# Expert layer: the matmuls of four experts take turns, one strip of output partitions after the other

## The chip, the cores and the metric

The kernel runs on one core of a Trainium2 chip. The metric is the device time of one execution in microseconds (us). The engines are TensorE (PE; its weight loads are shown apart, as PEld), VectorE (DVE), ScalarE (ACT), GpSimd (POOL) and SyncE (SP), which here issues the transfers.

## The reference, cut to what matters

The program is one layer of a perceiver on 128 tokens of width 256: cross-attention to 12544 context rows, a linear self-attention, and a layer of 16 experts of which each token uses one. The change touches the expert layer alone:

```python
gate_logits = tokens.astype(jnp.float32) @ gate_w.T
combine_weights, sec_mask = _top1_router(gate_logits, capacity)      # capacity 10
dispatch = jnp.einsum('sec,sd->ecd', sec_mask.astype(tokens.dtype), tokens)
h = jax.nn.gelu(jnp.einsum('ecd,edf->ecf', dispatch, w1))            # w1: 16 x 256 x 1024
expert_out = jnp.einsum('ecf,efd->ecd', h, w2)                       # w2: 16 x 1024 x 256
out = jnp.einsum('sec,ecd->sd', combine_weights.astype(tokens.dtype), expert_out)
```

## The kernel before

Most of the time goes into the cross-attention, a loop over the context in chunks. The expert layer comes last, and its code lies in the functions `up`, `turn_hidden`, `down` and `combine` of TensorE's program, with the counterparts `square_hidden` on ScalarE (L618) and `inner`, `gelu` and `take_y` on VectorE (L909 to L922).

An expert has room for 10 tokens and is given 32 places (`CS`). So four experts (`QE`) fill the 128 partitions of a bank of accumulators: expert j of a group writes partitions 32j to 32j+31, a strip. There are four groups (`NQ`), q = 0 to 3.

- `up(q)` multiplies the tokens sent to each of the four experts with its w1: two halves of 512 columns, each the sum of two matmuls (k = 0, 1) over 128 of the 256 input rows. That is 16 matmuls. The result is in `bank[q % 2]`.
- ScalarE squares it, VectorE forms the inner polynomial, ScalarE takes the tanh, VectorE multiplies: the GELU, in two halves.
- `turn_hidden(q)` transposes the eight blocks of 128 columns, and ScalarE copies them to `hT` (L634).
- `down(q)` multiplies with w2: for each expert eight matmuls (t = 0 to 7) of 256 columns that add up in its strip of bank 6. That is 32 matmuls. VectorE copies the result to `y` (L922).
- `combine(q)` weighs `y` back to the tokens and adds it up in bank 7.

TensorE's order is written out: up(0), four transposes of the combine weights (L1212), and then for each q up(q + 1), turn_hidden(q), combine(q - 1), down(q), where they exist. At the end come combine(3), VectorE's addition of the layer's input (L931) and the store (L429).

The weights arrive in units of 1 MB, one for an expert's w1 or w2, in the order in which TensorE uses them: w1 of group 0, w1 of group 1, w2 of group 0, w1 of group 2, w2 of group 1, and so on. There is room for 19 of the 32 units; 7 lie in `early`, 8 in `late_mem`, one each in `Wo_sb`, `bd`, `Pall` and `WT`. `next_unit` makes TensorE wait for a unit's transfer. The last matmul that reads a unit raises `unit_used`, and SyncE then issues the transfer of a later unit into its place (L408):

```python
for n in range(UNITS, len(units)):
    sp.wait_ge(unit_used, n - UNITS + 1)
    load_unit(n)
```

ScalarE and VectorE wait for the same count: `square_hidden(q)` for the last expert of up(q), `take_y(q)` for the last expert of down(q). All matmuls of TensorE's program are issued by the helper `mm` and so have its line, L936; transposes have lines of their own.

Of the kernel before, what the change touches and what calls it, by code (L numbers as in the profile page):

```python
# [15 lines left out]
D = 256  # L16
KH = D // P
# [6 lines left out]
BANK = 512  # L24
# [26 lines left out]
FT = FF // P  # L51
CAP = 10
CS = 32
QE = P // CS
# [15 lines left out]
def perceiver_layer(nc, x, ctx_in, Wq, Wk, Wv, Wo, W_qkv, proj, W_out, b_out, gate_w, w1, w2, out):  # L70
# [6 lines left out]
    with ExitStack() as ctx:  # L77
# [3 lines left out]
        def sem(name):  # L81
            return ctx.enter_context(nc.semaphore(name))
# [3 lines left out]
        def bk(i, n=BANK):  # L86
            return bank[i // 2][:, i % 2, 0:n]
# [122 lines left out]
        hT = kp[1].rearrange("p (t n) -> p t n", t=FT)  # L210
# [95 lines left out]
        unit_used = sem("unit_used")  # L306
# [24 lines left out]
        def skip_first(eng, semaphore, count):  # L331

            if not isinstance(count, int) or count > 0:
                eng.wait_ge(semaphore, count)
# [599 lines left out]
        def _(pe):  # L934
            def mm(out_, lhsT, rhs, start=True, stop=True):
                return pe.matmul(out_, lhsT, rhs, start=start, stop=stop, skip_group_check=True)  # L936
# [3 lines left out]
            for g in range(4):  # L940
                for j in range(2 * g, 2 * g + 2):
                    for k in range(KH):
                        ins = pe.transpose(bk(g)[:, (j % 2 * KH + k) * P:(j % 2 * KH + k + 1) * P],  # L943
                                           Wk_sb[:, k, j * P:(j + 1) * P], ident[:, :])
# [11 lines left out]
            for j in range(HP):  # L956
                for k in range(KH):
                    ins = mm(bk(4 + j // 4)[:, j % 4 * P:(j % 4 + 1) * P], Wq_sb[:, k, j * P:(j + 1) * P],
                             xnT[:, k, :], k == 0, k == KH - 1)
# [29 lines left out]
            for r in (0, DH):  # L989
                if r:  # L990
                    pe.wait_ge(A_even, 1)
                for k in range(KH):
                    for g in range(NG):
                        for h in range(g * GH + r // DH, (g + 1) * GH, 2):
                            ins = mm(bk(k * NG + g)[:, h % GH * P:(h % GH + 1) * P],
                                     WkT[r:r + DH, h // 2, k * P:(k + 1) * P], qT[r:r + DH, h // 2, :])
# [6 lines left out]
            for n in range(3):  # L1003
                pe.wait_ge(A_ready, n + 1)
                for m in range(4 * n, 4 * n + 4):
                    ins = pe.transpose(bk(n)[:, m % 4 * P:(m % 4 + 1) * P],  # L1006
                                       Wqkv_sb[m % 6][:, m // 6 * P:(m // 6 + 1) * P], ident[:, :])
                ins.then_inc(wT_ps, 1)
            pe.wait_ge(A_ready, 4)
            for k in range(KH):  # L1010
                for r in range(2):
                    ins = pe.transpose(bk(3)[:, (k * 2 + r) * P:(k * 2 + r + 1) * P],
                                       Wout_sb[r][:, k * P:(k + 1) * P], ident[:, :])
            ins.then_inc(wT_ps, 1)
            pe.wait_ge(A_ready, 5)
            for k in range(KH):
                ins = pe.transpose(bk(4)[:, k * NE:(k + 1) * NE], gate_sb[:, k * P:(k + 1) * P], ident[0:NE, 0:NE])
# [84 lines left out]
            for j in range(HP):  # L1102
                if j % 4 == 0:
                    pe.wait_ge(O_ready, j // 4 + 1)
                ins = pe.transpose(bk(j // 4)[:, j % 4 * P:(j % 4 + 1) * P], O[:, j * P:(j + 1) * P], ident[:, :])  # L1105
                if j % 4 == 3:
                    ins.then_inc(OT_ps, 1)
            for j in range(HP):
                if j % 4 == 0:
                    pe.wait_ge(OT_ready, j // 4 + 1)  # L1110
                ins = mm(bk(2, D), OT[:, j, :], Wo_sb[:, j, :], j == 0, j == HP - 1)
# [3 lines left out]
            for j in range(4):  # L1115
                for k in range(KH):
                    ins = mm(bk(4)[:, j * P:(j + 1) * P], WqkvT[:, k, j * P:(j + 1) * P], xnT[:, k, :], k == 0, k == KH - 1)
            ins.then_inc(qkv_ps, 1)
            for k in range(KH):
                ins = mm(bk(5, D), xnT[:, k, :], WqkvT[:, k, 2 * D:3 * D], k == 0, k == KH - 1)  # L1120
# [4 lines left out]
            for n in range(4):  # L1125
                for h in range(4 * n, 4 * n + 4):
                    ins = mm(bk(4 + n)[:, h % 4 * P:(h % 4 + 1) * P], bd[:, h // 8, h % 8 * F:(h % 8 + 1) * F],
                             qkT[:, h // 8, :])
                ins.then_inc(feat_ps, 1)
            for h in range(H):  # L1130
                if h % 4 == 0:
                    pe.wait_ge(feat_ready, h // 4 + 1)
                ins = mm(bk(0)[:, h * (HD + 1):(h + 1) * (HD + 1)], kp[h // 8][:, h % 8 * F:(h % 8 + 1) * F],
                         va[:, h, 0:HD + 1])
# [3 lines left out]
            for h in range(H):  # L1138
                ins = mm(bk(1)[:, h * (HD + 1):(h + 1) * (HD + 1)], qp[h // 8][:, h % 8 * P:(h % 8 + 1) * P],
                         kv[:, h, 0:HD + 1])  # L1140
            ins.then_inc(at_ps, 1)
            pe.wait_ge(at_ready, 1)
            for k in range(KH):
                ins = pe.transpose(bk(2)[:, k * P:(k + 1) * P], xn[:, k * P:(k + 1) * P], ident[:, :])
# [7 lines left out]
            for k in range(KH):  # L1152
                ins = mm(bk(5, NE), xnT[:, k, :], gateT[:, k, :], k == 0, k == KH - 1)
# [5 lines left out]
            for k in range(KH):  # L1159
                for s in (1, 0):  # L1160
                    ins = mm(bk(k), xn_split[:, s, k * P:(k + 1) * P], disp, s == 1, s == 0)
# [5 lines left out]
            def next_unit():  # L1167
                n = done[0]
                done[0] += 1
                pe.wait_ge(unit_loaded[n % UNITS], 16 * (n // UNITS + 1))  # L1170
                return unit[n % UNITS]

            def up(q):

                skip_first(pe, g_ready, 2 * (q - 1))
                for j in range(QE):
                    w = next_unit().rearrange("p (k f) -> p k f", k=KH)
                    c0 = (q * QE + j) * CS
                    for half in range(2):
                        for k in range(KH):  # L1180
                            ins = mm(bank[q % 2][j * CS:(j + 1) * CS, half, :], dispT[:, k, c0:c0 + CS],
                                     w[:, k, half * BANK:(half + 1) * BANK], k == 0, k == KH - 1)
                    ins.then_inc(unit_used, 1)

            def turn_hidden(q):
                for a in range(2):
# [7 lines left out]
            def down(q):  # L1194
                pe.wait_ge(hT_ready, 2 * q + 2)
                skip_first(pe, y_ready, q)
                for j in range(QE):
                    w = next_unit().rearrange("p (t d) -> p t d", t=FT)
                    for t in range(FT):
                        ins = mm(bk(6)[j * CS:(j + 1) * CS, 0:D], hT[:, t, j * CS:(j + 1) * CS], w[:, t, :],  # L1200
                                 t == 0, t == FT - 1)
                    ins.then_inc(unit_used, 1)

            def combine(q):

# [2 lines left out]
                mm(bk(7, D), combT[:, q, :], y, q == 0, q == NQ - 1).then_inc(y_summed, 1)  # L1208

            up(0)  # L1210
            for q in range(NQ):
                ins = pe.transpose(bk(7)[:, q * P:(q + 1) * P], comb[:, q * P:(q + 1) * P], ident[:, :])  # L1212
            ins.then_inc(combT_ps, 1)
            for q in range(NQ):
                if q + 1 < NQ:
                    up(q + 1)
                turn_hidden(q)
                if q > 0:
                    combine(q - 1)
                down(q)  # L1220
# [28 lines left out]
```

## Time and profile before

| what | value |
|---|---|
| median of 3 runs | 1217.66 us (1217.41 to 1218.87) |
| span of the profiled execution, first to last instruction | 1215.2 us |
| TensorE busy | 1174.9 us, 97% |
| VectorE busy | 1006.6 us, 83% |
| ScalarE busy | 941.3 us, 77% |
| expert layer, from its first matmul to the span's end | 1119.41 to 1215.17 us |

### The profile page before, as it was taken

To read this page: it belongs to the slowest core of one execution; us is meant where nothing else is said; L and a number is where in the kernel's file an instruction comes from. 1 tells how busy PE (TensorE), PEld (TensorE's weight loads), DVE (VectorE), ACT (ScalarE), POOL (GpSimd) and SP (SyncE) were. 2 spreads that over 40 slices of the span, in tenths; PEclk is the share of its full clock that TensorE was granted. 3 is DMA by queue.
4 is the path that set the end of the run, shared out by engine and by line. 5 is a ranking of instruction groups with operands and counts; after the bars stand their busy time and mean duration, and the time that the engine had idled before them with its cause. 6 is when DMAs were issued, how large, how long until landed. Compare 5 with 4: busy or idle time off the path is not lost.

```text
span 1215.2 us, 27372 instructions
## 1 busy us (share of the span) xinstructions
PE 1174.9 (97%) x9466; PEld 945.5 (78%) x9466; DVE 1006.6 (83%) x1840; ACT 941.3 (77%) x1724; POOL 303.3 (25%) x407
## 2 busy tenths in 40 slices
PE   7999999999999999999999999999999999776998
PEld 6888888888888888888888888888888888664344
DVE  4489999999999999999999999999999999952211
ACT  4498988889898888988889898888988888841110
POOL 2033223223133233223223133233223233400000
PEclk8999999999999999999999999999999999875999
DMA  7000000000000101001010000000000000593930
GB/s 243 1 1 32 2 1 30 0 30 0 30 0 0 30 0 30 0 0 30 0 30 0 30 0 0 30 0 30 0 0 30 0 1 1 211 335 113 331 118 5
DMA packets 37635, 52.49 MB, mean 43 GB/s; under 512 B 1234, under 2 KB 32739, under 8 KB 37603
## 3 DMA queue, kind: packets, MB, share of 16 engines
q1 hardware_dynamic: 37602, 52.06, 12.6%
q8 instruction: 21, 0.34, 0.1%
q14 instruction: 12, 0.09, 0.0%
HBM read 51.92 MB, written 0.13 MB: 43 GB/s over the span
## 4 chain that ended last, share of the span: by engine, by line
PE 95%; DVE 3%; ACT 1%; issue 1%; DMA 0%; SPq 0%; DVEq 0%; ACTq 0%
PE pair L936 90%; PE pair L1092 2%; PE pair L969 2%; DVE Pall L806 1%; DVE late_mem L754 0%; DMA late_mem<-in_L_xattn_Wk_dram 0%; ACT Vall L634 0%; PE pair L943 0%; PE pair L1006 0%; ACT Vall L618 0%; DVE ctxT L676 0%; ACT late_mem L576 0%; PE pair L1105 0%; PE pair L950 0%; DVE Oacc L813 0%
## 5 line engine op out<-in xcount | busy, mean ns | idle before, releaser
L936 PE MATMUL pair<-A_hi,ctxT 128*128 128x512 f32 x1568 | 493.5, 401 | 0.5 <-issue 0.5
L936 PEld LDWEIGHTS pair<-A_hi,ctxT 128*128 128x128 f32 x1568 | 280.5, 188 | 49.5 <-issue 0.6
L576 ACT ACTIVATE late_mem<-late_mem,columns 128x512 f32<-128x512 f32 x392 | 282.3, 720 | 15.6 <-DVE Pall L806 15.6
L572 ACT ACTIVATE Pall<-late_mem,columns 128x512 f16<-128x512 f32 x392 | 284.0, 725 | 0.5 <-DVE late_mem L754 0.4
L754 DVE TENSOR_TENSOR late_mem<-late_mem 128x512 f32<-128x512 f32 x392 | 269.7, 688 | 11.0 <-ACT late_mem L576 10.6
L806 DVE TENSOR_TENSOR Pall<-late_mem,Pall 128x512 f16<-128x512 f32 x392 | 267.3, 682 | 0.0
L545 ACT COPY late_mem<-pair 128x512 f32<-128x512 f32 x392 | 229.1, 584 | 36.0 <-PE pair L936 34.2
L936 PE MATMUL pair<-A_lo,ctxT 128*128 128x512 f32 x784 | 243.3, 391 | 0.0
L936 PE MATMUL pair<-Wv_hi,ctxT 128*128 128x512 f32 x784 | 242.3, 390 | 0.0
L769 DVE TENSOR_TENSOR late_mem<-late_mem 128x512 f32<-128x512 f32 x336 | 229.8, 684 | 7.5 <-ACT late_mem L545 7.3
L553 ACT ACTIVATE Vall<-pair,columns 128x512 f16<-128x512 f32 x196 | 135.5, 691 | 85.7 <-PE pair L936 85.7
L799 DVE SCALAR_TENSOR_TENSOR Vall<-pair,columns,Vall 128x512 f16<-128x512 f32 x196 | 146.4, 747 | 50.3 <-ACT Vall L553 50.2
L469 POOL TENSOR_SCALAR Oacc<-Oacc,alpha,columns 128x64 f32<-128x64 f32 x224 | 185.4, 842 | 0.0
L936 PEld LDWEIGHTS pair<-Vall,Pall 128*128 128x128 f16 x4704 | 152.2, 98 | 32.8 <-issue 25.0
L936 PEld LDWEIGHTS pair<-A_lo,ctxT 128*128 128x128 f32 x784 | 147.1, 188 | 32.0
L936 PEld LDWEIGHTS pair<-Wv_hi,ctxT 128*128 128x128 f32 x784 | 147.2, 188 | 31.9
L936 PE MATMUL pair<-Vall,Pall 128*128 128x65 f16 (+1 forms) x4704 | 165.5, 195 | 5.6 <-DVE Pall L806 5.5
L456 POOL TENSOR_TENSOR fall<-mold,mnew 128x4 f32<-128x4 f32 x56 | 44.2, 789 | 479.0 <-DVE mnew L759 479.0
L936 PE MATMUL pair<-Wv_lo,ctxT 128*128 128x512 f32 x392 | 121.1, 390 | 0.0
L464 POOL TENSOR_TENSOR mold<-mnew,ones 128x4 f32<-128x4 f32 x56 | 29.9, 534 | 263.0 <-ACT alpha L565 199.3
L936 PEld LDWEIGHTS pair<-Wv_lo,ctxT 128*128 128x128 f32 x392 | 73.6, 188 | 15.9
L618 ACT ACTIVATE Vall<-pair 128x512 f32<-128x512 f32 x8 | 4.3, 594 | 52.8 <-PE pair L936 52.8
(169 smaller groups left out, 829.6 us busy)
## 6 DMA issues: line engine op xcount, KB each, us to landing
early<-in_L_ffn_w_dram SPq DMA_DIRECT2D x14, 1024.0 KB, 8.7
late_mem<-in_L_ffn_w_dram SPq DMA_DIRECT2D x14, 1024.0 KB, 10.7
late_mem<-in_ctx_dram SPq DMA_DIRECT2D x14, 896.0 KB, 5.1
late_mem<-in_L_xattn_Wk_dram SPq DMA_DIRECT2D x1, 1024.0 KB, 5.1
late_mem<-in_L_xattn_Wq_dram SPq DMA_DIRECT2D x1, 1024.0 KB, 7.3
late_mem<-in_L_xattn_Wv_dram SPq DMA_DIRECT2D x1, 1024.0 KB, 11.5
Wo_sb<-in_L_xattn_Wo_dram SPq DMA_DIRECT2D x1, 1024.0 KB
Wo_sb<-in_L_ffn_w_dram SPq DMA_DIRECT2D x1, 1024.0 KB, 15.9
```

What stands on the lines that cost most here:

```text
L456: pool.tensor_tensor(fall[:, hs4], mold[:, hs4], mnew[:, hs4].bitcast(F32), ALU.subtract).then_inc(fall_ready, 1)
L464: pool.tensor_tensor(mold[:, hs4], mnew[:, hs4].bitcast(F32), ones[:, 0:GH], ALU.mult).then_inc(mold_ready, 1)
L469: ins = pool.tensor_scalar(Oacc[:, h, 0:DH], Oacc[:, h, 0:DH], alpha[:, h:h + 1], rho[:, 0:1], ALU.mult, ALU.mult)
L545: nc.scalar.copy(ring[:, k % RING, :], bk(k % 2)).then_inc(copied, 1)
L553: nc.scalar.activation(V_hi[:, j, half * 8:half * 8 + 8, 0:DH], values_at(k // 2).rearrange("p (h d) -> p h d", d=DH), ACT.Copy, scale=sig ...
L572: nc.scalar.activation(P_hi[:, s[1] % PR, :], dbuf[s[1] % 2], ACT.Exp, bias=lnp[:, 0:1], scale=SCALE).then_inc(phi_ready, 1)
L576: nc.scalar.activation(pfull[s[1] % 2], dbuf[s[1] % 2], ACT.Exp, bias=lnp[:, 0:1], scale=SCALE).then_inc(exp_done, 1)
L754: v.tensor_tensor(dbuf[s[1] % 2], ring[:, s[1] % RING, :], mrow[s[1] // CT % 2], ALU.subtract).then_inc(d_ready, 1)
L769: v.tensor_tensor(tops[g % 2], ring[:, (k - 1) % RING, :] if j == 1 else tops[g % 2], ring[:, k % RING, :], ALU.max).then_inc(topped, 1)
L799: v.scalar_tensor_tensor(V_lo[:, jj, half * 8:half * 8 + 8, 0:DH], values_at(k // 2).rearrange("p (h d) -> p h d", d=DH), sigma, V_hi[:, j ...
L806: v.tensor_tensor(P_lo[:, s[1] % PR, :], pfull[s[1] % 2], P_hi[:, s[1] % PR, :], ALU.subtract).then_inc(p_ready, 1)
L936: return pe.matmul(out_, lhsT, rhs, start=start, stop=stop, skip_group_check=True)
```

## The change

In `up` and in `down` the loop over the four experts moves from the outside to the inside. The matmuls are the same, and each strip's matmuls keep their order; between two of one strip now come those of the three other strips. The waits for the four units move to the stage's beginning, and `unit_used` is raised four times at its end, by the last matmul of each expert.

```diff
             def up(q):
                 skip_first(pe, g_ready, 2 * (q - 1))
-                for j in range(QE):
-                    w = next_unit().rearrange("p (k f) -> p k f", k=KH)
-                    c0 = (q * QE + j) * CS
-                    for half in range(2):
-                        for k in range(KH):
+                w = [next_unit().rearrange("p (k f) -> p k f", k=KH) for j in range(QE)]
+                for half in range(2):
+                    for k in range(KH):
+                        for j in range(QE):
+                            c0 = (q * QE + j) * CS
                             ins = mm(bank[q % 2][j * CS:(j + 1) * CS, half, :], dispT[:, k, c0:c0 + CS],
-                                     w[:, k, half * BANK:(half + 1) * BANK], k == 0, k == KH - 1)
-                    ins.then_inc(unit_used, 1)
+                                     w[j][:, k, half * BANK:(half + 1) * BANK], k == 0, k == KH - 1)
+                            if half == 1 and k == KH - 1:
+                                ins.then_inc(unit_used, 1)
...
             def down(q):
                 pe.wait_ge(hT_ready, 2 * q + 2)
                 skip_first(pe, y_ready, q)
-                for j in range(QE):
-                    w = next_unit().rearrange("p (t d) -> p t d", t=FT)
-                    for t in range(FT):
-                        ins = mm(bk(6)[j * CS:(j + 1) * CS, 0:D], hT[:, t, j * CS:(j + 1) * CS], w[:, t, :],
+                w = [next_unit().rearrange("p (t d) -> p t d", t=FT) for j in range(QE)]
+                for t in range(FT):
+                    for j in range(QE):
+                        ins = mm(bk(6)[j * CS:(j + 1) * CS, 0:D], hT[:, t, j * CS:(j + 1) * CS], w[j][:, t, :],
                                  t == 0, t == FT - 1)
-                    ins.then_inc(unit_used, 1)
+                        if t == FT - 1:
+                            ins.then_inc(unit_used, 1)
```

On TensorE in up(1), whose first three experts have their weights in `early` and whose fourth has them in `late_mem`, the order is (minus before, plus after; L1190 are the transposes behind it, L1214 those ahead of it, L1212 before):

```order
-L936 MATMUL pair<-early,Vall 32x512 x12
-L936 MATMUL pair<-late_mem,Vall 32x512 x4
-L1190 MATMUL pair<-ident,Vall 128x128 x8
+L1214 MATMUL pair<-ident,Oacc 128x128 x4
+L936 MATMUL pair<-early,Vall 32x512 x3
+L936 MATMUL pair<-late_mem,Vall 32x512
+L936 MATMUL pair<-early,Vall 32x512 x3
+L936 MATMUL pair<-late_mem,Vall 32x512
```

The fourth expert's four matmuls stood behind the twelve of the others; now one of them follows each three.

On TensorE in down(1), where each of the four experts has its weights in another place (`bd`, `Pall`, `WT`, `early`), the order is:

```order
-L936 MATMUL pair<-bd,Vall 32x256 x8
-L936 MATMUL pair<-Pall,Vall 32x256 x8
-L936 MATMUL pair<-WT,Vall 32x256 x8
-L936 MATMUL pair<-early,Vall 32x256 x8
+L936 MATMUL pair<-bd,Vall 32x256
+L936 MATMUL pair<-Pall,Vall 32x256
+L936 MATMUL pair<-WT,Vall 32x256
+L936 MATMUL pair<-early,Vall 32x256
+L936 MATMUL pair<-bd,Vall 32x256
+L936 MATMUL pair<-Pall,Vall 32x256
```

Eight matmuls of one expert in a row have become one of each expert in turn. The order of the other engines' instructions stays as it was.

## Rows read from the trace of the kernel before

**Rows 1.** The page: busy tenths in 40 slices; one line of transfers.

```profile
PE   7999999999999999999999999999999999776998
DMA  7000000000000101001010000000000000593930
...
late_mem<-in_L_ffn_w_dram SPq DMA_DIRECT2D x14, 1024.0 KB, 10.7
```

**Rows 2.** Chain of waits, 1115 to 1216 us: start, duration, what.

```profile
1119.41 10.84 PE pair L936 x32
...
1130.24 0.59 PE pair L1212 x4
1130.83 8.81 PE pair L936 x32
...
1141.78 19.36 PE pair L936 x94
...
1163.28 19.36 PE pair L936 x94
...
1184.77 11.52 PE pair L936 x64
...
1196.38 0.42 DVE Pall L922
...
1199.40 11.52 PE pair L936 x64
1210.91 0.03 issue
```

**Rows 3.** Timeline of up(1) from its third expert to its fourth.

```profile
1136.00 0.62 PE L936 MATMUL pair<-late_mem,Vall 128*32 128x512 f32 x1
...
1136.42 0.59 PE L936 MATMUL pair<-early,Vall 128*32 128x512 f32 x1
1136.43 0.11 PEld L936 LDWEIGHTS pair<-early,Vall 128*32 128x32 f32 x1 [0.29 <-issue]
1136.45 0.59 PE L936 MATMUL pair<-late_mem,Vall 128*32 128x512 f32 x1
...
1136.85 0.59 PE L936 MATMUL pair<-early,Vall 128*32 128x512 f32 x1
...
1136.88 0.59 PE L936 MATMUL pair<-late_mem,Vall 128*32 128x512 f32 x1
```

**Rows 4.** Timeline of down(1) from its first expert to its second.

```profile
1166.11 0.38 PE L936 MATMUL pair<-bd,Vall 128*32 128x256 f32 x1
...
1166.14 0.38 PE L936 MATMUL pair<-Pall,Vall 128*32 128x256 f32 x1
...
1166.32 0.38 PE L936 MATMUL pair<-bd,Vall 128*32 128x256 f32 x1
```

**Rows 5.** Windows: length, busy time (instructions) by engine, granted clock, DMA share, GB/s.

```profile
1047.50:1055.20 7.70, 3.47 (x65) 2.70 (x65) 7.67 (x15) 6.40 (x11) 0.70 (x1) 1.00 0.99 394
1055.20:1075.60 20.40, 14.22 (x148) 11.79 (x149) 14.46 (x26) 14.14 (x23) 5.76 (x7) 0.50 0.87 325
...
1119.40:1123.40 4.00, 3.99 (x6) 0.90 (x8) 0.00 (x0) 0.00 (x0) 0.00 (x0) 0.50 0.01 4
1123.50:1140.00 16.50, 16.50 (x68) 4.98 (x65) 3.42 (x6) 3.17 (x6) 0.00 (x0) 1.00 0.82 303
```

**Rows 6.** Windows around the transfers of the experts' weights.

```profile
1132.00:1140.00 8.00, 8.00 (x34) 2.48 (x33) 2.37 (x5) 1.60 (x3) 0.00 (x0) 1.00 1.02 414
1140.00:1160.00 20.00, 18.86 (x100) 8.40 (x99) 3.76 (x7) 2.87 (x6) 0.00 (x0) 1.00 1.09 351
1166.00:1167.00 1.00, 1.00 (x10) 0.53 (x9) 0.00 (x0) 0.00 (x0) 0.00 (x0) 1.00 0.02 5
1076.00:1080.00 4.00, 1.73 (x9) 1.20 (x8) 1.76 (x6) 0.20 (x1) 0.00 (x0) 1.00 1.10 349
```

**Rows 7.** Timeline of SyncE at the first reload.

```profile
1125.06 0.37 SPq L408 DMA_DIRECT2D early<-in_L_ffn_w_dram  x1
```

**Rows 8.** Timeline of VectorE at the end of the first GELU.

```profile
1133.04 1.47 DVE L917 SCALAR_TENSOR_TENSOR Vall<-Vall,pair 128x512 f32<-128x512 f32 x2
```

## The prediction

> **What bounds the kernel now.** I read the page's slices first, then the chain of waits over the expert layer, then TensorE's own instructions where one expert ends and the next begins, and last the transfers. The slices [rows 1] show TensorE at 9 tenths nearly throughout; the change touches only the last part, after 1119.4 us, where the transfers are busy too. The chain there [rows 2] is almost all TensorE: 10.84 us for the first up stage, 8.81 us for the second, two pieces of 19.36 us (a down stage and the next up stage), two of 11.52 us (a down stage each). Between them lie short pieces of ScalarE and VectorE, which the change doesn't touch.
>
> Each FP32 matmul of the program stands in the trace as two records, so an up stage has 32 (4 experts x 4 matmuls x 2) and a down stage 64. At an expert's end [rows 3] a strip's own records follow each other by 0.43 us (1136.42, 1136.85), and the next expert's run beside them, 0.03 us behind (1136.45, 1136.88). In down the step is 0.21 to 0.22 us, again with two strips side by side [rows 4]. So two strips already run together at full speed, though only for four records at each boundary: the second up stage takes 8.81 / 0.43 = 20 steps for 32 records (4 x 8 less 3 x 4), and down 11.52 / 0.216 = 53 for 64 (4 x 16 less 3 x 4 is 52). Elsewhere one strip works and three stand idle.
>
> **The change part by part.**
>
> Matmuls, weight loads and transposes keep their number. What goes is the queueing of one strip behind another. With the four experts alternating, each strip has its next record close behind in the program. If four strips run side by side as two do now, an up stage takes 8 steps and a down stage 16. That removes 12 x 0.43 = 5.2 us per up and 36 x 0.216 = 7.8 us per down, four times each: 52 us of TensorE's time. Four weight loads fit in a step: a second strip starts 0.03 us behind the first [rows 3, 4], so four need about 0.12 us of the 0.216. More than two strips at once is in no row. The bounds are 2 (seen) and 4 (the array's strips); I take 4, because the two strips of [rows 3, 4] lose no time to each other; were the engine to look only the five records ahead that would explain today's depth of four, three strips would run (11 and 22 steps).
>
> The Trainium skill speaks against this in "TensorE: Matmul & The Clock Gate", Part 3, "The mechanism": matmuls are said to start and end strictly in program order, without reordering. The trace disagrees: a matmul of the later expert starts at 1136.00, before the earlier expert's at 1136.42 [rows 3]. By the rule, alternation would give two strips at a time, which is the first rival.
>
> Waits. Each stage now waits for four units of weights before its first matmul, and gives all four back at its end. In the first up stage this costs no time: it still takes one expert's eight steps, which now end for all four when the first expert's did. So the first reload is issued at 1125.06 as before [rows 7], and the next three right behind it. If four strips don't run together, the releases come later by the extra steps; that is in the rivals.
>
> What is late next: the transfers. Of 32 units of 1024 KB [rows 1], 19 are in memory before the layer, 13 are reloaded in it. In order they are one of down, four of up and eight of down; I read 1132 to 1140 as up's rate (414 GB/s) and 1140 to 1160 as down's (351 GB/s) [rows 6]: 4 x 1.049 MB / 414 + 9 x 1.049 / 351 = 10.1 + 26.9 = 37 us. Before, they took from 1125.06 to about 1166.5, where the row falls to 5 GB/s, so 4.4 us were start and gaps. The last down began at 1199.40 [rows 2], 33 us later, so nobody waited. Now three issues come up to 5 us earlier, which can save at most the gaps; I take 0.5 us: the last unit is there at 1166.0.
>
> TensorE's own schedule. First up: starts 1119.41, released 1125.1. Its GELU took 4.3 us, from 1130.24 to VectorE's end at 1134.51 [rows 2, 8]; from 1125.1 that gives 1129.4, just beside the second up stage, which now runs 1125.7 to 1129.4. The first down starts 2.1 us after that stage's end, as now (1139.64 to 1141.78), so at 1131.5. From one down to the next: 16 x 0.216 + 8 x 0.43 + 0.16 (the last record takes 0.59) + 2.1 = 9.2 us, so the third down could start at 1150. Its weights end 4 units x 3.0 us before the last, at 1154. The third down ends 1157.6, the 3.1 us of VectorE, transposes and ScalarE that now lie between its end (1184.77 + 11.52) and 1199.40 [rows 2] follow, and the last down could start at 1161. It waits for the last unit until 1166.1. So of the 52 us a part is given back to the transfers.
>
> The last down stage then starts after some 6 us without matmuls. What the clock does: it was granted at 0.50 from 1055.2, after a stretch with TensorE busy 3.47 of 7.70 us, and was still 0.50 in 1119.4 to 1123.4, the first four microseconds of the first up stage, before it came back [rows 5]. So I expect 1.2 GHz for the first 4.1 us of the last down: 9.5 steps of 0.43, and 5.5 of 0.216: 5.3 us to its last record, 5.7 with that record's 0.38. At 2.4 GHz throughout it is 3.6, at 1.2 GHz throughout 6.9. After it come 4.3 us as before (1210.91 to 1215.17: copy, combine, addition, store) [rows 2].
>
> Sum: 1166.0 + 0.1 + 5.7 + 4.3 = 1176.1 against a span of 1215.2: 39.1 us less. The page gives no more of the profiled execution than its span; the runs' median, 1217.66 us, is 2.5 above it, and I keep that distance. Forecast: **1178.5 us**. Own range: last unit at 1164.7 (no gaps) with the full clock gives 1175; last unit at 1167 with the half clock 1181, or 1182 with three strips, whose first stage releases 1.3 us later.
>
> **The rivals.**
>
> Two strips at a time. For it: only two are ever seen together, and two records of one matmul follow each other on the same strip, so an engine that starts matmuls in order would overlap only the second of one with the first of the next. Against it: the reordering in [rows 3]. Stages take 16 and 32 steps. The first up ends 8 x 0.43 = 3.4 us later and so do the reloads (1169.4, hidden again); a pass is 6.9 + 6.9 + 2.3 = 16.1 us; downs start at 1138.4, 1154.5, 1170.6, and after 7.1 + 3.1 the last at 1181; with 6.9 + 4.3 the span ends at 1192: **1195 us**.
>
> Alternation costs the overlap: changing strips at every matmul makes weights load only when the array is empty, so nothing runs together. Then up takes 32 steps and down 64, 5.2 and 2.6 us more than now, four times each: +31, **1249 us**, slower. It decides as soon as fewer steps overlap than the 12 per stage that do today. Against it: the load of the earlier strip at 1136.43 lies in the middle of the other strip's matmuls [rows 3], and both go on at their step.
>
> For this rival too the Trainium skill has a sentence, on the same page in the same section: weight loads overlap running matmuls only where the row group differs; here only the column group differs, so by it the loads would stand alone. The trace disagrees, by the same load.
>
> Four matmul streams slow the transfers. For it: both use the same memory, and the end now hangs on them. Against: 349 GB/s with TensorE busy 1.73 of 4 us, 351 with it busy 18.86 of 20 [rows 6]. A fifth more than the 37 us would bring the last unit 7.4 us later: **1186 us**.
>
> The order of the program doesn't matter, since the engine picks what runs: the same 12 steps overlap as now, **1217.7 us**. Against: the overlap now ends exactly four records deep at each boundary, so it does depend on what stands near in the program.
>
> **How the numbers follow.** Forecast with its own range 1175 to 1182: 0.74. Two strips, or a clock that stays at half through the layer (it doubles each step, which costs about the same): 0.12. Slower transfers: 0.07. No difference: 0.03. Slower: 0.04. The range goes from 1173 to 1196 to take in two strips. A measurement here tells about 0.2% (2.4 us) from no change: faster 0.93, same 0.03, slower 0.04.
>
> **What would show it.** In the trace after: four strips' records 0.03 us apart with the same strip's next 0.43 (up) or 0.216 (down) behind; up stages of 3.5 us; the second-last and last down stages started by a transfer and not by ScalarE, with idle TensorE before them; a granted clock of 0.5 at the last one's start; transfers ending near 1166 with the row rate still near 350 GB/s. The forecast is wrong if stages take 16 and 32 steps, if the last down is not released by its weights, or if the transfers end later than 1168.

## The result and the profile after

| | before | after |
|---|---|---|
| median | 1218.26 us (4 runs) | 1177.82 us (1175.77 to 1180.82, 4 runs) |
| ratio | | 0.967 (95% interval 0.9642 to 0.9698) |
| span of the profiled execution | 1215.2 us | 1175.4 us |
| layer: first up's start to the span's end | 95.8 us | 56.4 us |

The kernel became 3.3% faster, and the forecast was 1178.5 us.

TensorE's rows in down(1), where each expert's weights have another name, answer to [rows 4]. The columns are start, duration, engine, line, operation, tiles, shapes and count.

```profile
1140.27 0.38 PE L936 MATMUL pair<-bd,Vall 128*32 128x256 f32 x1
1140.28 0.38 PE L936 MATMUL pair<-Pall,Vall 128*32 128x256 f32 x1
1140.29 0.38 PE L936 MATMUL pair<-WT,Vall 128*32 128x256 f32 x1
1140.29 0.38 PE L936 MATMUL pair<-early,Vall 128*32 128x256 f32 x1
1140.49 0.38 PE L936 MATMUL pair<-bd,Vall 128*32 128x256 f32 x1
```

Four records, one of each strip, start within 0.02 us, and the next of the same strip comes after 0.22 us. That is the same step that one strip alone needed. Four at once cost no more than one.

The chain of waits after answers to [rows 2]; the columns are start, duration, what.

```profile
1118.95 5.30 PE pair L936 x32
1124.25 0.59 PE pair L1214 x4
1124.85 3.69 PE pair L936 x32
...
1130.68 7.22 PE pair L936 x96
...
1140.03 7.22 PE pair L936 x96
1147.25 0.66 SPq L408
...
1150.90 2.91 SPq L408
...
1153.86 11.72 DMA late_mem<-in_L_ffn_w_dram
1165.58 0.14 issue
1165.71 5.44 PE pair L936 x64
1171.16 0.03 issue
```

The first up fell from 10.84 to 5.30 us, the second from 8.81 to 3.69, and a down with the next up behind it from 19.36 to 7.22. But from 1147 on the chain is no longer TensorE: it runs through SyncE's issues and the last transfer. The last down starts 0.13 us after that transfer's landing at 1165.58.

The windows after, which answer to [rows 5, 6], have the stretch, its length, busy time and instructions of PE, PEld, DVE, ACT and POOL, the granted clock, the DMA share and GB/s.

```profile
1132.00:1138.00 6.00, 6.00 (x79) 2.51 (x72) 1.62 (x3) 0.15 (x2) 0.00 (x0) 1.00 1.02 412
...
1153.10:1159.80 6.70, 5.90 (x56) 3.14 (x60) 0.00 (x0) 0.00 (x0) 0.00 (x0) 0.50 1.10 348
...
1165.70:1166.70 1.00, 0.98 (x20) 0.76 (x24) 0.00 (x0) 0.00 (x0) 0.00 (x0) 1.00 0.00 0
1166.75:1170.10 3.35, 3.35 (x39) 2.15 (x32) 0.00 (x0) 0.00 (x0) 0.00 (x0) 0.50 0.02 5
1170.20:1173.50 3.30, 1.56 (x18) 0.61 (x10) 0.84 (x2) 0.00 (x0) 0.00 (x0) 1.00 0.00 0
```

The transfers move at 348 and 412 GB/s, as before, with four strips reading. The clock was at half in the third down and in most of the last.

TensorE's row at the third down's start and ScalarE's row ahead of the last down close the picture; the bracket has the idle time before the row and what ended it.

```profile
1153.90 0.64 PE L936 MATMUL pair<-early,Vall 128*32 128x256 f32 x2 [5.32 <-DMA late_mem<-in_L_ffn_w_dram]
...
1162.53 1.14 ACT L634 ACTIVATE Vall<-pair 128x512 f32<-128x512 f32 x2 [11.76 <-PE pair L1191]
```

TensorE stood idle for 5.32 us before the third down, which a transfer released. The input of the last down was ready at 1163.67, 1.9 us before its weights.

Executions of one kernel differ by several us (1171.63 to 1183.12 us in one set below, at granted clocks of 0.977 and 0.965 over the span), and the expert layer starts at 1118.95 us in one profile and at 1123.72 in another whose code ahead of it is the same, so beside the medians I compare the length of the layer in the profiles.

### The profile page after: what moved, and what is told of

Its sections match the earlier page's. It is cut to its first block, busy times and chain, and to the rows that moved or that the text cites. A ratio compares the mean times of both kernels' runs of the same rounds, so it can differ in the third digit from the quotient of the medians.

```text
span 1175.4 us, 27384 instructions
## 1 busy us (share of the span) xinstructions
PE 1128.6 (96%) x9466; PEld 927.7 (79%) x9466; DVE 1006.7 (86%) x1840; ACT 940.7 (80%) x1724; POOL 303.9 (26%) x407
## 4 chain that ended last, share of the span: by engine, by line
PE 93%; DVE 3%; DMA 1%; ACT 1%; issue 1%; SPq 1%; DVEq 0%; ACTq 0%
PE pair L936 88%; PE pair L1092 2%; PE pair L969 2%; DMA late_mem<-in_L_ffn_w_dram 1%; DVE Pall L806 1%; SPq L408 1%; DVE late_mem L754 0%; DMA late_mem<-in_L_xattn_Wk_dram 0%; PE pair L943 0%; PE pair L1006 0%; DVE ctxT L676 0%; ACT Vall L618 0%; ACT late_mem L576 0%; ACT Vall L634 0%; PE pair L1105 0%
## 5 line engine op out<-in xcount | busy, mean ns | idle before, releaser
L676 DVE TENSOR_TENSOR ctxT<-pair,ctxT 128x512 fp32r<-128x512 f32 (+1 forms) x56 | 34.6, 623 | 12.2 <-ACT ctxT L499 12.1
## 6 DMA issues: line engine op xcount, KB each, us to landing
late_mem<-in_L_xattn_Wv_dram SPq DMA_DIRECT2D x1, 1024.0 KB, 11.4
```

Of the source, the lines that this page charges most:

```text
L676: v.tensor_tensor(lo, bk(at, n * D).rearrange("p (j n) -> p j n", j=n), hi.bitcast(F32), ALU.subtract).then_inc(ctxlo_ready, 1)
```

## The experiments

The theory: the change saves the steps of TensorE that the strips spent waiting for each other, until the transfers of the weights set the end. The main rival for the missing 12 us (52 us of steps, 39 of span): the low clock and the engines between the stages ate them, and the transfers only happen to land then.

**Only up alternates.** The loop of `down` is that of the kernel before.

```diff
             def down(q):
-                w = [next_unit().rearrange("p (t d) -> p t d", t=FT) for j in range(QE)]
-                for t in range(FT):
-                    for j in range(QE):
+                for j in range(QE):
+                    w = next_unit().rearrange("p (t d) -> p t d", t=FT)
+                    for t in range(FT):
```

> Only the up stages alternate; down goes expert by expert as before. Theory (TensorE's steps count until the transfers bind): the first two up stages lose 12 steps of 0.43 us each (5.2), the later two 4.3 each, since the overlap of the preceding down's last four records with the next up's first ones goes; together 19 us, nothing of it given back, as the last down starts near 1180, after the last weights (1166): 1199 us. Rival (the steps saved are eaten by a lower clock or by the GELU between the stages): clearly less than 19 us, above 1205.

Measured: 1200.08 us (1198.08 to 1202.34), ratio 0.9841 (0.9824 to 0.9857), that is 19.0 us by the medians; the layer is 76.8 us, 19.0 less than before. The chain:

```profile
1123.72 5.79 PE pair L936 x32
...
1135.93 14.95 PE pair L936 x90
...
1170.11 11.52 PE pair L936 x64
```

A down with the next up takes 14.95 in place of 19.36 us, so the later ups save 4.4 us each; the downs stay at 11.52. Nothing is given back.

**Only down alternates.** The loop of `up` is that of the kernel before.

```diff
             def up(q):
-                w = [next_unit().rearrange("p (k f) -> p k f", k=KH) for j in range(QE)]
-                for half in range(2):
-                    for k in range(KH):
-                        for j in range(QE):
+                for j in range(QE):
+                    w = next_unit().rearrange("p (k f) -> p k f", k=KH)
+                    for half in range(2):
+                        for k in range(KH):
```

> Only the down stages alternate; up goes expert by expert. Theory: 36 steps of 0.216 us less in each down (7.8 us), 0.9 less of that in the first two, where a down's last records ran beside the next up: 29.4 us, nothing given back, since the last down starts near 1177: 1188.5 us. Together with the up-only kernel that is 48 us, against the 40 us of both: the difference is what the transfers take back. Rival (the parts add up to 40): about 1197 us.

Measured: 1189.98 us (1187.19 to 1192.04), ratio 0.9769 (0.9753 to 0.9785); layer 65.9 us, 29.8 less than before. Alone the two parts save 19.0 + 29.8 = 48.8 us of layer, together 39.3. The 9.5 us between are lost only where both are there. The last two downs run at a granted clock of 1.00:

```profile
1169.94 3.78 PE pair L936 x64
...
1176.83 3.78 PE pair L936 x64
```

They take 3.78 us each, at 2.4 GHz. TensorE's longest gap from 1160 us to the last of them is 1.29 us.

**No reloads, in both orders.** Both kernels leave out the 13 transfers, and from the 20th unit on the stages use stale weights.

```diff
-            for n in range(UNITS, len(units)):
-                sp.wait_ge(unit_used, n - UNITS + 1)
-                load_unit(n)
...
-                pe.wait_ge(unit_loaded[n % UNITS], 16 * (n // UNITS + 1))
+                if n < UNITS:
+                    pe.wait_ge(unit_loaded[n], 16)
```

> The changed kernel without the 13 reloads in the expert layer: the stages from the last expert of down(1) on use the weights that lie in the units from before. Theory (the transfers set the end): passes of 9.35 us, downs at 1130.7, 1140.0, 1149.4, the last at 1156, 3.6 us at full clock and 4.3 behind it: span 1164, time 1166.4 us. Rival (the end is set by the clock and by the engines between the stages, the transfers only happen to land then): no change, 1177.8 us.

> The kernel before without the same 13 reloads. Theory: the transfers were hidden behind TensorE's steps there, so the time stays at 1218 us within 0.2%. Rival (the reloads slow TensorE's steps, by sharing the memory): some us faster, in both kernels alike.

Measured: with alternation the layer falls from 56.4 to 45.1 us, 11.4 less, and the profiled execution took 1165.9 us; the median was 1170.84 (1165.90 to 1171.52), ratio to before 0.9608 (0.9592 to 0.9624). That median is 4.4 us above the 1166.4 expected and 7.0 below the changed kernel's 1177.82. In the order of before: 1218.72 us, ratio 0.9998 (0.9985 to 1.0011). So the transfers cost nothing before; after, they cost 11 us of the profiled layer and 7 us by the medians. Of the 11.4 us, 9.4 are an earlier start of the last down, counted from the first up's end (32.0 us against 41.5), and 1.7 are the clock in it (3.78 us against 5.44). The rival, by which nothing changes, falls; what is left of it are these 1.7 us. The chain with alternation and without reloads (lines are shifted by three):

```profile
1140.12 7.22 PE pair L933 x96
...
1149.47 3.78 PE pair L933 x64
...
1156.36 3.78 PE pair L933 x64
```

The last down starts at 1156.36, where the theory had 1156.

**The last unit in halves.** The last transfer is split in two, each with its semaphore; the last down waits for the second ahead of t = 4.

```diff
+                if n == len(units) - 1:
+                    sp.dma_start(dst[:, 0:FT // 2], src[:, 0:FT // 2]).then_inc(unit_loaded[n % UNITS], 16)
+                    sp.dma_start(dst[:, FT // 2:FT], src[:, FT // 2:FT]).then_inc(last_half, 16)
+                    return
...
+                    if q == NQ - 1 and t == FT // 2:
+                        pe.wait_ge(last_half, 16)
```

> The changed kernel with the very last unit loaded in two transfers of half its rows each; the last down waits for the second half only ahead of its fifth t. Theory (the last landing plus what must still run behind it sets the end): the last down can start 1.5 us earlier, at about 1164.2, when TensorE is ready for it too; the second half is there 1.5 us later, before 8 of the 16 steps are done. Layer from its first matmul to the span's end 55.0 us against 56.5, time 1176.5. Rival (the end hangs on TensorE's and ScalarE's readiness at 1164): no gain.

Measured: layer 54.85 us, 1.6 less; time 1174.80 (1169.00 to 1177.93), ratio 0.9627 (0.9595 to 0.966), which overlaps with the changed kernel's 0.9642 to 0.9698. The layer agrees with the theory; by the runs alone it is not told apart.

**Pieces of 8 KB for w2.** The transfer gives a partition eight neighbouring rows of w2, and the transposes take every eighth column, so that the first of them now wait for both halves of the GELU.

```diff
-                    ... w[e].rearrange("(t p) d -> p t d", p=P)
+                    ... w[e].rearrange("(p t) d -> p t d", p=P)
...
+                pe.wait_ge(g_ready, 2 * q + 2)
                 for a in range(2):
-                    pe.wait_ge(g_ready, 2 * q + a + 1)
...
-                        ... hh[q % 2][:, t * P:(t + 1) * P],
+                        ... hh[q % 2].rearrange("p (c t) -> p t c", t=FT)[:, t, :],
```

> The changed kernel with w2 loaded as 8 KB per partition in one piece (row f = 8p + t in place of 128t + p), and the hidden transposes reading every eighth column to match. Theory (the nine down units of 1 KB pieces move at 351 GB/s, the up units of 4 KB pieces at 414): at the higher rate they take 9 x 0.45 = 4.1 us less, and the end comes that much earlier: layer 52.4 us, time 1174. Rival (the rate doesn't depend on the pieces, or reading every eighth column makes the transposes longer by more): 1178 or later.

Measured: layer 51.6 us, 4.8 less; time 1175.27 (1172.68 to 1178.10), ratio 0.9655 (0.9625 to 0.9684). The rate of the down weights, windows of this kernel:

```profile
1146.00:1157.00 11.00, 6.97 (x95) 3.86 (x83) 3.92 (x8) 3.21 (x6) 0.00 (x0) 1.00 1.01 418
```

418 GB/s in place of 348, so a unit takes 2.5 us in place of 3.0. Reading every eighth column cost the transposes little: against the changed kernel a record's median went from 273 to 276 ns and its mean from 281 to 307, and the median of their weight loads from 141 to 193 ns.

**Room for a twentieth unit.** Six of its eight pieces lie behind the seventh unit in `early`, two in memory free by then; it is loaded before the layer.

```diff
+        spare = early[:, EARLY_UNITS * KH * FF:EARLY_UNITS * KH * FF + 6 * D].rearrange("p (t d) -> p t d", d=D)
+        unit += [None]
...
+        spare_2 = Vf[:, INNER + NE * CS:2 * INNER].rearrange("p (t d) -> p t d", d=D)
...
+            sp.dma_start(spare, src[:, 0:6]).then_inc(unit_loaded[UNITS - 1], 16)
+            sp.dma_start(spare_2, src[:, 6:8]).then_inc(unit_loaded[UNITS - 1], 16)
```

> The changed kernel with room for a twentieth unit, in memory that lies unused by then, loaded before the layer in two transfers: 12 reloads in place of 13. Theory: the transfers of the layer are 3.0 us shorter, the last unit is there at 1162.6; TensorE's readiness moves too, since the third down waits for its weights: last down at about 1162.7, layer 53.5 us, time 1175. Rival (transfers only happen to land when TensorE is ready): less than 1 us.

Measured: layer 53.3 us, 3.2 less; time 1175.68 (1168.61 to 1179.34), ratio 0.966 (0.9633 to 0.9687). The chain still ends through the last transfer, and its last down ran longer than in the changed kernel, 5.98 us against 5.44:

```profile
1144.88 11.81 DMA late_mem<-in_L_ffn_w_dram
1156.68 0.14 issue
1156.82 5.98 PE pair L943 x64
```

So three edits that only bring the last weights earlier shorten the layer by 1.6, 4.8 and 3.2 us, where 1.5, 4.1 and 3.0 were expected. These lengths also hold the clock in the first up and in the last down. From the first up's end to the last down's start, which leaves out both, it is 41.5, 41.6 and 41.5 us in the three profiles with the changed kernel's own transfers (that kernel, its repetition, and the kernel with two matmuls more, both below). In the three edits it is 39.9, 36.5 and 38.0 us: 1.6, 5.0 and 3.5 less. By the times of the runs alone none of the three is told from the changed kernel, since all three intervals overlap with 0.9642 to 0.9698.

**Two matmuls more before the layer.**

```diff
+            pe.wait_ge(unit_loaded[0], 16)
+            mm(bk(7), ident[:, :], unit[0][:, 0:BANK])
             pe.wait_ge(mask_ready, 1)
...
+            mm(bk(7), ident[:, :], unit[0][:, 0:BANK])
             pe.wait_ge(comb_ready, 1)
```

> The changed kernel with two more matmuls of 128x512 in bank 7, whose result is not used: one ahead of the wait for the mask, one ahead of the wait for the combine weights, where TensorE waits now, before the expert layer. Theory (the first up stage runs its first four steps at 1.2 GHz, and the first release of weights, on which all transfers hang, comes that much later): with the clock back before it, four steps take 0.43 in place of 0.85 us: layer 1.7 us shorter, time 1176. Rival (two matmuls do not bring the clock back): the same time or up to 0.5 us longer, as TensorE reaches the waits later.

Measured: 1180.55 us (1177.83 to 1181.63), ratio 0.9688 (0.9661 to 0.9714): no gain. Its windows:

```profile
1110.00:1122.60 12.60, 8.70 (x18) 3.92 (x17) 6.09 (x24) 3.43 (x7) 0.00 (x0) 0.50 0.26 85
1122.70:1126.90 4.20, 4.20 (x20) 0.97 (x24) 0.00 (x0) 0.00 (x0) 0.00 (x0) 0.50 0.00 0
...
1169.90:1174.00 4.10, 3.66 (x64) 2.37 (x64) 0.24 (x1) 0.00 (x0) 0.00 (x0) 1.00 0.02 4
```

TensorE was busy for 8.70 of the 12.60 us ahead of the layer and the clock stayed at half, into the first up as before. The edit did not bring the clock back, so whether an earlier first release helps was not tested. The layer of this profile is 55.2 us, since its last down happened to run at the full clock.

**Alternation in pairs.** Strips 0 and 1 by turns to the end of a stage, then 2 and 3.

```diff
-                for half in range(2):
-                    for k in range(KH):
-                        for j in range(QE):
+                for pair in range(2):
+                    for half in range(2):
+                        for k in range(KH):
+                            for j in (2 * pair, 2 * pair + 1):
```

> Experts alternate in pairs: strips 0 and 1 by turns to the end of the stage, then strips 2 and 3. It tells what bounds how far ahead the engine starts a record. If it looks some four records ahead in program order, the second pair starts when two steps of the first are left (the last four records are two of each strip): up 14 steps, 6.0 us, down 30 steps, 6.5 us. If four records of each strip may wait, the second pair starts four steps ahead: up 12 steps, 5.2 us, down 28 steps, 6.0 us. If matmuls start strictly in program order, the two strips overlap only half: more than 16 and 32 steps. The time lies between the up-only kernel's and the changed one's in each case, near 1187 us.

Measured, one run: 1181.98 us, layer 60.8 us. The layer is 4.4 us longer than with all four, not 9: the time that I expected (1187) was too high, as it left out that with all four the transfers take most of the difference back; in the pairs' chain no transfer stands. What the run was for is told by the timeline of its second up; the first pair began at 1126.91 and its weights are in `early`, the fourth expert's in `late_mem`:

```profile
1128.67 0.62 PE L936 MATMUL pair<-late_mem,Vall 128*32 128x512 f32 x1
1129.08 0.63 PE L936 MATMUL pair<-early,Vall 128*32 128x512 f32 x3
1129.12 0.59 PE L936 MATMUL pair<-late_mem,Vall 128*32 128x512 f32 x1
1129.51 0.63 PE L936 MATMUL pair<-early,Vall 128*32 128x512 f32 x3
1129.55 0.59 PE L936 MATMUL pair<-late_mem,Vall 128*32 128x512 f32 x1
1129.94 0.63 PE L936 MATMUL pair<-early,Vall 128*32 128x512 f32 x3
1129.98 0.59 PE L936 MATMUL pair<-late_mem,Vall 128*32 128x512 f32 x1
```

The fourth strip starts with the fifth of eight steps (1126.91 + 0.45 + 3 x 0.43 = 1128.65), when four steps of the first pair are left: 12 steps in all. At that moment eight records of the first pair still stand ahead in program order, four of each strip. So it is four per strip, not four in program order.

**All three edits on the transfers.** 8 KB pieces, twentieth unit and last unit in halves, as in the diffs above; beside it the changed kernel again, unedited, on the same chip.

> The changed kernel with the three edits that each brought the last weights earlier: 8 KB pieces for w2, a twentieth unit, the last unit in halves. Theory (transfers bind until they are earlier than TensorE; without reloads the last down could begin 37.4 us after the first up's start): 12 reloads at 2.5 us end near 39 us after that start, less half a unit for the last down's begin: 38.3; with 3.6 to 5.7 us for it and 4.3 behind, a layer of 46 to 48 us, time 1167 to 1170. Rival (the three gains add up whatever TensorE does: 4.8 + 3.2 + 1.6): a layer of 46.9 us. Neither holds if the layer stays above 50 us.

> The changed kernel once more, on the same chip as the combination: 1178 us, layer 56 us; a layer 3.5 to 2.1 us shorter or longer by the clock in the last down alone.

Measured: 1170.45 us (1169.31 to 1172.07), ratio to before 0.962 (0.958 to 0.9661), just above the 1167 to 1170 expected; the changed kernel again 1182.54 (1171.63 to 1183.12), ratio 0.9713 (0.9671 to 0.9754) in the same comparison, 4.5 us above the 1178 expected. The layer is 45.7 us against 56.9. Its chain:

```profile
1138.58 21.27 DMA late_mem<-in_L_ffn_w_dram
1159.85 0.14 issue
1159.98 3.76 PE pair L948 x64
```

The first half of the last unit lands 38.0 us after the layer's start (1121.89), where 38.3 was expected; without any reloads the last down began 37.4 us after it. So the transfers are nearly hidden again. The rival that adds the three single gains gives 46.9 us of layer, the theory 46 to 48: the measured 45.7 lies just below both and doesn't tell them apart. The count from the first up's end to the last down's start does: 1.6, 5.0 and 3.5 us less than 41.5 would be 31.4, below the 32.0 of the kernel without reloads, and 32.8 was measured. The combination is the fastest of all kernels run here that compute the whole layer, 1.0% below the changed kernel beside it. The intervals of the ratios just part (0.9661 against 0.9671), and the changed kernel's fastest execution, 1171.63 us, lies within the combination's range.

## Why the prediction was right

- Four strips run side by side. Forecast: up in 8 steps, down in 16. Measured: eight starts 0.43 us apart in the second up, 16 starts 0.22 apart in down. The forecast took four from a trace that showed two, and the trace after shows all four. The three-strip case, an engine that looks some records ahead in program order, is refuted by the pairs as well.
- The Trainium skill has matmuls start and end in program order ("TensorE: Matmul & The Clock Gate", Part 3, "The mechanism"). The trace disagrees again: by that rule up would have taken 16 steps or more, and it took 8. Before the change records of the next strip had already overtaken [rows 3], and after it the first records of strips 2, 3 and 4 overtake the second of strip 1.
- Waits at the stage's begin. Forecast: free in the first stage. Measured: the first reload is issued 5.3 us after the first up's start, against 5.65 before [rows 2, 7], so nothing was lost.
- The transfers set the end. Forecast: last unit at 1166.0, first release to last landing 40.9 us. Measured: landing at 1165.58, first release at 1124.27, so 41.3 us. I had taken 0.5 us of gain from earlier issues; against the 41.4 of before it was 0.1. That the transfers set the end is shown by removal (11.4 us of the layer) and by three edits that moved the landing.
- TensorE's readiness for the last down. Forecast: the third down runs from 1154 to 1157.6, and the last could start at 1161. Measured: the third down began at 1153.90, but most of it ran at half the clock, so it took 6.6 us in place of 3.6, and the last could start at 1163.7. The landing at 1165.58 hid this miss.
- The price of the last down. Forecast 5.7 us, measured 5.44. The mechanism was half wrong. I had the first 4.1 us at 1.2 GHz, after some 6 us without matmuls; but the long gap, 5.32 us, stood ahead of the third down and only 2.24 us ahead of the last, which began at 2.4 GHz, fell to half after 1 us, and came back 3.4 us later (windows above). The sum was nearly the same because the low stretch happened to be about as long, which is luck. The reading behind it was loose too: between the two low stretches that I read as one, the clock had been at 1.00 [rows 6, 1076 to 1080]. In other executions the same stage takes 3.75 us (the kernel with two matmuls more) to 5.98 (twentieth unit), so this term alone moves the time by 2 us.
- The sum. Span 1175.4 against 1176.1. The distance from span to time was 1.8 us (1177.24 for the execution with a span of 1175.4), not the 2.5 that I kept, which compared a median with the span of one execution. The forecast of 1178.5 for a median of 1177.82 is a little better than its terms, and in part luck: a second set of runs of the same kernel had a median of 1182.54, above my own range of 1175 to 1182. The 1164.7 at that range's low end is not worked out either; 1125.1 plus 37 us is 1162.1.
- The rivals. Two strips (1195), a loss of the overlap (1249) and no difference (1217.7) are out by the starts of the records. Slower transfers (1186) are out by 348 and 412 GB/s with four strips.

What stays open: why the half clock falls into the last down where it does. With gaps of 5.32 and 2.24 us ahead of the third and the last down it fell there in the changed kernel; with 5.27 and 3.77 us in the kernel with two matmuls more the last down ran at 1.00 throughout. In the kernel without reloads the longest gap from 1130 us on was 1.29 us and the last down took 3.78 us; with all three edits it was 1.89 us and 3.76. No run here kept TensorE busy through the wait ahead of it.

## What to carry to other kernels

Where matmuls use a strip of the output partitions only, write the strips in turn: a strip's records queue behind each other, and the strips beside it stand idle unless their records are close in the program. Before counting such a saving, look for the resource that was hidden behind the steps that go; here the weights' transfers took back 11 us of the layer, and the next gain came from making them shorter and starting the last stage on half a unit, not from TensorE.

## What the runs showed of the hardware that was not expected

- In down(1) all four strips start within 0.02 us (1140.27 to 1140.29), not 0.03 us apart each, as the two strips at an expert's end were [rows 3], from which I reckoned 0.12 us for four weight loads.
- A strip's records wait up to four deep without holding up other strips, counted per strip: at an expert's end [rows 3] the next strip starts with four of one strip's records left, in the pairs (one run) with four of each of two.
- The same 1 MB of weights moves at 348 GB/s in pieces of 1 KB and at 418 in pieces of 8 KB; the up weights in pieces of 4 KB at 412.
- With two more matmuls of 128x512 ahead of the layer, TensorE was busy for 8.70 of 12.60 us, and the granted clock stayed at 0.50 there and in the first 4.2 us of the layer.
